# Fewer filler products, full rows, reordered transfers and moved VectorE, GpSimd and ScalarE steps in a gated Mamba / FFN / attention / MoE block on eight cores

**Profiler page.** One profiled execution on the slowest core, in us unless ns is written; L12 is line 12 of the kernel. 1 busy time (PEld: TensorE's weight loads), 2 busy tenths in 40 slices (PEclk: granted clock), 3 DMA queues, 4 the chain that ended last, 5 costly groups with the idle time before them and its releaser, 6 DMA issues.

```text
span 99.3 us, 1952 instructions; the slowest of 8 cores (98.8 to 99.5 us)
## 1 busy us (share of the span) xinstructions
PE 91.2 (92%) x722; PEld 75.8 (76%) x722; DVE 58.6 (59%) x119; ACT 60.6 (61%) x147; POOL 50.8 (51%) x68
## 2 busy tenths in 40 slices
PE   5999998899999999789999899867999999999980
PEld 4777776688988997578999899556998656777860
DVE  1008489999997999499942604792295584302110
ACT  0517998999999999659854337016856424415400
POOL 7100799998999859899999770810000200000000
PEclk9999999999999999999999999999999999999999
DMA  2979922699999999960000000000000000000001
GB/s 49 301 194 316 307 107 73 212 342 276 310 327 313 330 330 322 364 226 12 0 0 0 7 0 0 0 0 7 0 7 0 0 0 0 0 0 0 0 0 53
DMA packets 2936, 11.87 MB, mean 119 GB/s; under 512 B 344, under 2 KB 872, under 8 KB 2544
## 3 DMA queue, kind: packets, MB, share of 16 engines
q1 hardware_dynamic: 2624, 11.41, 36.4%
q10 hardware_dynamic: 304, 0.35, 1.1%
HBM read 11.62 MB, written 0.14 MB: 118 GB/s over the span
## 4 chain that ended last, share of the span: by engine, by line
PE 66%; POOL 17%; DVE 6%; issue 5%; ACT 3%; DVEq 0%; POOLq 0%
PE ps L1203 12%; PE ps L1191 6%; POOL diag L418 6%; PE ps L1044 6%; PE ps L925 5%; PE ps L1035 4%; PE ps L1137 4%; PE ps L1016 4%; POOL pb L375 4%; PE ps L1062 3%; PE ps L1125 2%; DVE mxf L822 2%; PE ps L1144 2%; POOL sp_m L364 2%; PE ps L1094 2%
## 5 line engine op out<-in xcount | busy, mean ns | idle before, releaser
L768 DVE TENSOR_TENSOR_SCAN hb<-dA,ps 128x512 f32<-128x512 f32 x15 | 17.5, 1208 | 1.2 <-PE ps L1016 0.6
L1016 PEld LDWEIGHTS ps<-diag,duT 128*128 128x128 f32 x96 | 12.2, 192 | 1.6 <-ACT duT L609 0.7
L605 ACT ACTIVATE dA<-dt_sb,negA 128x255 f32<-128x255 f32 x30 | 13.1, 500 | 0.2 <-DVE hb L768 0.2
L1203 PE MATMUL ps<-w13s,bT 128*128 128x352 f32 (+1 forms) x40 | 13.0, 465 | 0.0
L1016 PE MATMUL ps<-diag,duT 128*128 128x128 f32 x96 | 12.4, 276 | 0.5 <-ACT duT L609 0.5
L375 POOL TENSOR_TENSOR pb<-hb,csb 128x256 f32<-128x256 f32 x15 | 10.7, 734 | 1.5 <-DVE hb L768 1.4
L1203 PEld LDWEIGHTS ps<-w13s,bT 128*128 128x128 f32 x40 | 7.2, 190 | 3.6 <-DVE xmean L899 0.5
L339 POOL TENSOR_SCALAR mags<-mags 128x512 f32<-128x512 f32 x4 | 6.0, 1488 | 7.6 <-ACT mags L638 7.6
L1035 PE MATMUL ps<-pb,cst 128*128 128x256 f32 x32 | 9.4, 387 | 0.0
L589 ACT ACTIVATE raw_gu<-ps,r 128x176 f32<-128x176 f32 x10 | 4.1, 407 | 7.9 <-PE ps L1203 7.9
L876 DVE SCALAR_TENSOR_TENSOR csb<-ps,rt,raw_gu 128x176 f32<-128x176 f32 x8 | 3.1, 398 | 7.3 <-ACT raw_gu L589 7.3
(11 more groups left out here) (232 smaller groups left out, 200.3 us busy)
## 6 DMA issues: line engine op xcount, KB each, us to landing
w13s<-in_w SPq DMA_DIRECT2D x2, 1764.0 KB, 18.5
w2s<-in_w SPq DMA_DIRECT2D x1, 1792.0 KB, 25.1
raw_gu<-in_w_gu SPq DMA_DIRECT2D x3, 512.0 KB, 9.1
raw_dn<-in_w_dn SPq DMA_DIRECT2D x1, 768.0 KB, 10.7
csb<-c_rows SPq DMA_DIRECT2D x1, 704.0 KB, 7.6
wo<-in_w_o SPq DMA_DIRECT2D x1, 512.0 KB, 11.6
con<-in_cons SPq DMA_DIRECT2D x1, 406.0 KB, 9.2
csb<-c_rows SPq DMA_DIRECT2D x1, 320.0 KB, 5.7
```

What stands on the lines that cost most here:

```text
L605: a.activation(dA[:, n % 3, e, 1:L], dt_sb[:, e, 1:L], ACT.Exp, scale=negA[:, e, n:n + 1]).then_inc(sem["dA"], 1)
L768: v.tensor_tensor_scan(flat(hb[:, n % 3]), flat(dA[:, n % 3]), ps[:, input_bank(n), :], 0.0, ALU.mult, ALU.add).then_inc(sem["h"], 1)
L1016: mm = pe.matmul(to, duT[:, t, e * P:e * P + P], diag[:, t, DIAG.index(n), :], start=True, stop=True)
L1203: mm = pe.matmul(ps[:, GB[g % NG], 0:w], bT[:, k, :], w13s[:, k, o:o + w], start=(k == 0), stop=(k == K2 - 1))
```

**Starting point.**

- median of 3 runs: 103.22 us (101.6 to 104.56)
- profiled execution: 101.39 us, span 99.5 us on the slowest core, 98.8 to 99.5 on the eight
- granted TensorE clock, mean by core: 0.999 to 1.0
- busy: PE 91.2 us, ACT 60.6, DVE 58.6, POOL 50.8
- chain that ended last: PE 66%, POOL 17%, DVE 6%, issue 5%, ACT 3%
- DMA: 11.87 MB, of them 11.41 on the SyncE queue

**Reference program.**

```python
x = x + tanh(g_xattn[0]) * mamba(ctx, layernorm(x))   # 16-state selective scan over ctx, gate silu(z)
x = x + tanh(g_ffn[0])   * ffn_fp8(layernorm(x))      # gate, up, down weights rounded to float8_e4m3
x = x + tanh(g_xattn[1]) * attention(layernorm(x), ctx)  # 16 heads, 240 + 16 keys
x = x + tanh(g_ffn[1])   * moe(layernorm(x))          # 8 experts, top 2, and a shared one

# mamba, the part that the change touches
x = silu(conv1d(in_proj(hidden)) + conv_b)
dt_low, Bm, Cm = split(x_proj(x))
dt = softplus(dt_proj(dt_low) + dt_b);  A = -exp(A_log)
state = state * exp(dt * A) + (dt * x) * B;  y = sum_n state * C    # for each of 256 steps
y = (y + D * x) * silu(z)
```

**Change tried.**

- TensorE's fillers ahead of the first projection go from five of 256 columns and one of 128 to two and two; those ahead of the product that needs the convolution go from four of 128 to two.
- The tile of the step-size weights has 128 rows instead of 8, of which GpSimd zeroes all and a transfer fills 8.
- The small constants and the keys load by the SyncE queue instead of ScalarE's, in another order; the gate and up weights load as 512, 1536 and 1024 columns instead of three times 1024.
- The skip term D * x is formed by VectorE in the head instead of by ScalarE in the scan, and is the first, not a late, term in its PSUM bank.
- The last rounding step of piece 0 moves on GpSimd from the head into the scan. The first rounding step of piece 6 moves from the scan to behind it, and its magnitude on ScalarE later too.
- State 11 becomes a scaled state, so GpSimd builds one diagonal fewer in each half.
- ScalarE's exp of A_log moves from ahead of the softplus terms to behind them.

```diff
@@ -30,7 +30,7 @@
-DIAG_G = (1, 2, 3, 4), (6, 8), (10, 11, 12), (13, 14, 15)
+DIAG_G = (1, 2, 3, 4), (6, 8), (10, 12), (13, 14, 15)
 DIAG = DIAG_G[0] + DIAG_G[1] + DIAG_G[2] + DIAG_G[3]
@@ -61,10 +61,10 @@
 GU_N, DN_N = MF * K2 * 2 * P, MF * D
-QW = GU_N // 3
 QP = 512
+GU_AT = 0, QP, 4 * QP, GU_N
 GU_PIECES, DN_PIECES = GU_N // QP, DN_N // QP
-PIECES = [(f"wgu{i * QP // QW}", i * QP) for i in range(GU_PIECES)] + [("wdn", i * QP) for i in range(DN_PIECES)]
+PIECES = [(f"wgu{0 if i < 1 else 1 if i < 4 else 2}", i * QP) for i in range(GU_PIECES)] + [("wdn", i * QP) for i in range(DN_PIECES)]
 QUANT = len(PIECES)
@@ -118,7 +118,8 @@
         wB = cst[:, C_WB:C_WB + K2 * NS].rearrange("p (k c) -> p k c", k=K2)
-        dtws = sb("dtws", [DTR, 2 * D])
+        dtws = sb("dtws", [P, 2 * D])
         wc = sb("wc", [P, K2, 2 * P])
@@ -271,7 +272,7 @@
         def scaled_du(n):
-            return (sp[:, 0], sp[:, 1], sp[:, 2])[SCALED.index(n)]
+            return sp[:, SCALED.index(n) % 3]
@@ -309,11 +310,11 @@
             def gate_up(i):
-                return f"wgu{i}", raw_gu[:, i * QW:i * QW + QW], w_gu[:, i * QW:i * QW + QW]
+                return f"wgu{i}", raw_gu[:, GU_AT[i]:GU_AT[i + 1]], w_gu[:, GU_AT[i]:GU_AT[i + 1]]
             def load(name, dst, src):
                 s.dma_start(dst, src).then_inc(came[name], 16)
-            for name, dst, src in (("start", st_in[:, :], start), gate_up(0), ("wkv", wkv[:, :], w_kv), ("wkvd", wkvd[:, :], w_kvd), ("xz", xzs[:, :, :], xz),
-                                   ("cons", con[:, :], cons), ("wq", wqT[:, :, :], w_q), gate_up(1)):
+            for name, dst, src in (("start", st_in[:, :], start), ("small", cst[:, :], small_c), gate_up(0), ("xz", xzs[:, :, :], xz),
+                                   ("keys", kin[:, :, :], keysT), ("wkv", wkv[:, :], w_kv), ("wkvd", wkvd[:, :], w_kvd), ("cons", con[:, :], cons), ("wq", wqT[:, :, :], w_q), gate_up(1)):
                 load(name, dst, src)
@@ -350,6 +351,7 @@
                 yield 0
+                g.memset(dtws[:, :], 0.0).then_inc(sem["pool_const"], 1)
                 g.memset(mhalf[:, :], -0.5).then_inc(sem["pool_const"], 1)
@@ -362,7 +364,6 @@
                     g.tensor_scalar(sp_m[:, e, :], sp_x[:, e, :], SMALL, None, ALU.is_gt).then_inc(sem["sp_mask"], 1)
-                rounding_step(0, 2)
                 for i in range(3):
@@ -376,8 +377,7 @@
                 g.wait_ge(sem["p_last"], 1)
-                rounding_step(6, 1)
-                rounding_step(6, 2)
+                rounded(6)
                 rounded(7)
@@ -430,7 +430,7 @@
                 yield T["scan"] + T["d"] * 2.5 + 1
-                g.wait_ge(sem["pool_const"], 1)
+                g.wait_ge(sem["pool_const"], 2)
                 g.wait_ge(sem["zstat"], 4)
@@ -447,8 +447,8 @@
             def pieces():
-                yield T["scan"] + T["d"] * 12.2 + 1
-                rounding_step(6, 0)
+                yield T["scan"] + T["d"] * 9.2 + 1
+                rounding_step(0, 2)
@@ -468,8 +468,8 @@
                 yield 0
-                for name, dst, src in (("small", cst[:, :], small_c), ("dtw", dtws[:, :], dtw), ("keys", kin[:, :, :], keysT)):
-                    a.dma_start(dst, src).then_inc(came[name], 16)
+                a.wait_ge(sem["pool_const"], 1)
+                a.dma_start(dtws[0:DTR, :], dtw).then_inc(came["dtw"], 16)
                 a.preload_act_table_set("silu_and_others")
@@ -484,13 +484,13 @@
                 a.preload_act_table_set("natural_log_exp_and_others")
-                al = vec[:, V_AL:V_AL + 2 * NS].rearrange("p (a n) -> p a n", a=2)
-                a.activation(negA[:, :, :], al, ACT.Exp).then_inc(sem["act_const"], 1)
                 softplus_terms(0)
                 softplus_terms(1)
+                al = vec[:, V_AL:V_AL + 2 * NS].rearrange("p (a n) -> p a n", a=2)
+                a.activation(negA[:, :, :], al, ACT.Exp).then_inc(sem["act_const"], 1)
@@ -642,6 +642,9 @@
                 a.wait_ge(sem["duT"], 2)
+                if SCALED.index(n) >= 3:
+                    a.wait_ge(sem["dbu"], SCALED[SCALED.index(n) - 3])
                 for t in range(T2):
@@ -652,7 +655,7 @@
                 magnitude(2)
-                yield at(12.3)
+                yield at(NS + 0.1)
                 magnitude(6)
@@ -680,11 +683,6 @@
-            def constants():
-                yield T["scan"] + T["d"] * 12.7
-                for e in range(2):
-                    a.activation(ud[:, e, :], u_sb[:, e, L - OWN:], ACT.Copy, scale=vec[:, V_D + e:V_D + e + 1]).then_inc(sem["ud"], 1)
             def keys():
@@ -696,7 +694,7 @@
-            together(main(), magnitudes(), gate_of_z(), constants(), keys())
+            together(main(), magnitudes(), gate_of_z(), keys())
@@ -722,6 +720,10 @@
                         tap(e, s)
+                for e in range(2):
+                    v.wait_ge(sem["u"], e + 1)
+                    v.tensor_scalar(ud[:, e, :], u_sb[:, e, L - OWN:], vec[:, V_D + e:V_D + e + 1], None, ALU.mult).then_inc(sem["ud"], 1)
                 for e in range(2):
@@ -942,8 +944,8 @@
                 pe.wait_ge(sem["zero"], 1)
-                keep_up(7, 5, D)
-                keep_up(7, 1)
+                keep_up(7, 2, D)
+                keep_up(7, 2)
                 loaded(pe, "start")
@@ -954,7 +956,7 @@
                     pe.matmul(ps[:, DTP[e], 0:L], ident, vec[:, V_DTB + e:V_DTB + e + 1].to_broadcast([P, L]), start=True, stop=False)
-                keep_up(7, 4)
+                keep_up(7, 2)
                 pe.wait_ge(sem["setup"], 1)
@@ -1020,19 +1022,20 @@
                         if k == NS - 3:
-                            pe.wait_ge(sem["ud"], 2)
-                            pe.matmul(ps[:, YB, 0:D], ident, flat(ud), start=False, stop=False)
                                 pe.matmul(ps[:, X1C[c], 0:P], cNJ, xT[:, 1 - c, :], start=False, stop=False)
+                        if k == 0:
+                            pe.wait_ge(sem["ud"], 2)
+                            pe.matmul(ps[:, YB, 0:D], ident, flat(ud), start=True, stop=False)
                         if k == NS - 1:
                             pe.wait_ge(sem["p"], k + 1)
-                        pe.matmul(ps[:, YB, 0:D], ident, flat(pb[:, k % PBS]), start=(k == 0), stop=(k == NS - 1)).then_inc(sem["yacc"], 1)
+                        pe.matmul(ps[:, YB, 0:D], ident, flat(pb[:, k % PBS]), start=False, stop=(k == NS - 1)).then_inc(sem["yacc"], 1)
                 yield T["y"] + 1
```

**After the run.** Run time went up by 2.8%.

The changed kernel takes 104.64 us (median of 4 runs, 104.36 to 105.15) against 102.72 us for the kernel before in the same comparison: a ratio of 1.0275, 95% interval 1.0212 to 1.0338. It is slower, outside the range 100.2 to 103.0. A ratio leaves out executions over 1.5% above their kernel's fastest, so where a fall of the clock lengthens some executions of a kernel it is left out with them (the median keeps them), and where it lengthens all, as here, it stays in.

A forecast was written before the change was run, and what follows sets the result against it. The prediction took TensorE's fillers to bound the head: 1.5 us gained there, perhaps 0.5 in the scan, 0.5 given back by piece 6's late step; in sum 1.4 us off 103.22, so 101.8 us, range 100.2 to 103.0.

The forecast's parts named there:

- The projection starts 2.1 us earlier, and 1.5 us of it arrive at the second silu: Head: fewer TensorE fillers start the first projection about 2.1 us earlier; 1.5 us counted at the second silu, before at 10.77.
- The chain through the rows of C moves by as much: Head into scan: the chain through C's rows starts some 1.5 us earlier, its spread load taking 6.04 us either way.
- a tenth or two: Transfers ahead of C's spread load: carrying the same bytes, they may cost it a tenth or two of a us.
- Perhaps 0.5 us of [TensorE's shorter work in the scan] shows: Scan: TensorE sheds the skip term's 0.43 us and half of state 11's input; perhaps 0.5 us shows.
- Piece 6's first step behind the scan gives 0.5 us back: GpSimd behind the scan: about 1.5 us more, last rounding near 53.3 us, down product wanting it at 52.7 to 53.3; loses 0.5.
- The strongest way to end slower: Head: fewer fillers delay TensorE's full pace, doubling the head's products, and decays are held up; about 104.0 us; slower by over 2% 0.09.
- The decays held up by state 11: Scan, part of the slower case of about 104.0 us: ScalarE's added scaling for state 11 holds the decays up.

**Why the prediction was wrong.**

The forecast was 1.4 us faster; the kernel came out 2.75% slower (1.0275, interval 1.0212 to 1.0338).

The step that failed is what was to remain of the head's gain: of 1.5 us at the second silu, 1.4 were to be left at the end, and 0.2 were left at the FFN's first gate product (45.30 us for 45.54, medians of eight cores).

**The main cause** of what every core then lost is two side effects of the edits. A rounding step of weight piece 6 (of nine, counted from 0), moved behind the scan, makes the last piece of the down weights late for the FFN. And there are twelve TensorE instructions fewer (eight of the fillers, four by state 11), with which the last instruction fetch came beside the store of the output on three of eight cores. Cores whose clock stayed full went from a mean span of 98.8 us to 100.1; with the piece's step put back and twelve TensorE instructions added elsewhere, the few fillers being kept, they were back at 99.0, and the ratio fell from 1.0275 to 1.0059 (0.9995 to 1.0123). That ratio leaves out seven of twelve executions, of 105.4 to 106.7 us, in which the added instructions went with longer falls of the clock. With the step and the old fillers put back it was 1.0066 (1.0018 to 1.0113), over all of ten executions. On top of that, in each of the changed kernel's four executions at least one core had a fall of its clock in attention, which cost 2.0 us where it was traced; that is seen, and its frequency is not explained.

- **"The projection starts 2.1 us earlier, and 1.5 us of it arrive at the second silu": held, and was undersized.** The silu started at 8.83 instead of 10.77 us, 1.94 earlier, and the first scan product 1.92 earlier (16.94 against 18.86; these and the times below are of the slowest core of each trace, where no median is named).
- **"The chain through the rows of C moves by as much": failed.** The sum gave the loads ahead of it "a tenth or two". The write of C's rows was issued 2.06 us earlier, at 12.01 us, but took 3.20 us instead of 1.39: it shares a queue with 768 KB of gate and up weights that landed at 15.0. The spread load was issued at 15.22 instead of 15.47 us. The same bytes ahead do not mean the same wait: what counts is when they are through, and that did not come earlier (14.1 us before, 15.0 now). The Trainium skill, in "DMA: Bandwidth & Descriptors", section "Queues, rings and completion order", says that each DMA engine takes the descriptors of one ring in their order; the trace agrees, the write having landed 0.2 us after the load that was queued ahead of it. So of 1.9 us gained in the head 0.2 passed this point: GpSimd's first product by C started at 21.04 instead of 21.26 us by the median of the eight cores. (The slowest cores, with 21.06 against 21.64, flatter the change: the slowest core before had its rows later than any other of the eight.)
- **"Perhaps 0.5 us of [TensorE's shorter work in the scan] shows": failed, and with the wrong sign.** From the scan's first product to the FFN's first gate product the kernel before took 26.6 us where C's rows came in time, the changed one 27.1 (on two of eight cores; on the other six the late rows hide it). VectorE waited 0.73 us for ScalarE's decays and 0.82 us for GpSimd, where it had waited 0.64 before, and its last block of scans started 0.8 us later against the first product. State 11 gives ScalarE a scaling more, and the last rounding step of weight piece 0 (1.29 us) now stands between GpSimd's products there; which of them costs it was not tested.
- **"Piece 6's first step behind the scan gives 0.5 us back": the mechanism held, its size and the balance did not.** The last piece was done at 53.17 us, 53.3 having been forecast. From the first gate product to x2, the state behind the FFN, the kernel took 9.6 us instead of 8.8, so the step cost 0.8. And the forecast set it against 0.5 us won in the scan and a head gain that should remain on top. With 0.2 left, x2 was ready 0.5 us later than before (medians). Undoing this step alone took the ratio from 1.0275 to 1.0170.
- **The fetch at the end was in no term.** With twelve TensorE instructions fewer (710 for 722) the last 16 KB fetch, 0.9 to 1.5 us long, fell at the store on three of eight cores, and the wait for the store there was 2.3 to 2.6 us instead of 1.4. The kernel before, given the same filler columns in four products instead of ten, had this on five of eight cores and a ratio of 1.0088 (1.0035 to 1.0141), though not a column of work had changed. The profile does not name the engine that a fetch serves; that it moves with TensorE's instructions is read from these runs. The slowest of eight cores sets the time, so if three in eight are struck as in the one traced, I estimate that some core is in nearly every execution. The Trainium skill ("DMA: Bandwidth & Descriptors", "Queues, rings and completion order") says that a DMA engine goes round its queue rows one whole packet at a time; the trace agrees, with one engine's share of the store held up behind one 16 KB packet while the other fifteen finished.
- **The strongest way to end slower was well timed (104.0 us) for the wrong reason.** It had TensorE come to its full pace late, doubling the head's products. It came early: the step-size product took 1.03 us on the slowest core for 1.12 before. (The decays held up by state 11, which it named too, may be the 0.73 us above.) The same few fillers on the kernel before, without the full rows and the new order, did bring a slow head on four of eight cores, three with products at half pace (2.07 us) and one with a granted clock of 0.50 from 8.1 to 11.5 us, and the ratio was 1.0252 (1.017 to 1.0335). What lengthened the slowest core was a fall at 63.3 us, in attention: the granted clock went from 1.0 to 0.50, its lower level of 1.2 GHz, for seven microseconds and cost 2.0 us.

**What stays open** is why that fall came so often. A clock mean of 0.966 or 0.967, which goes with a fall of that length, was on some core in each of four executions of the changed kernel, and a mean of 0.966 or less in 14 of 44 of the kernel before. Where it comes is clear: in every trace but that of the run with the one-column products moved, the clock in attention went down 1.2 to 2.5 us after the start of the scores' first product, behind sixteen products of one column and among products of 32 rows; the kernel before has the same instructions there. The moment differs from core to core against the program; the Trainium skill ("TensorE: Matmul & The Clock Gate", "What's actually happening") says that the monitor's windows run on without regard to a kernel's start, with which this agrees. Neither side effect is needed for it: with the piece mended 7 of 24 cores fell, and with the old fillers back 22 of 32, against 15 of 32 in the changed kernel and 86 of 352 before. Of the 3.1 us by which the slowest core is longer than before on average (102.92 against 99.86), 1.3 are in the mean of the cores with a full clock, and the two side effects account for 1.1 of them; the other 1.8 I put down to these falls, and to their meeting a late store on the same core, as on the slowest one that was traced. That is argued, not shown by a run of its own, and part of it is the choice of executions: the 99.86 is over 29 executions with one such fall among them, and over all 44 of the kernel before but the one of 118.89 us it is 100.5. With the old fillers back three of four executions had such a fall, but no late store in the one that was traced, and the slowest core ended at 101.3. With both side effects undone by the old fillers and the piece's step, a fall of this length came in two of ten executions only; whether that is the edits' doing or chance four executions cannot say.

**What to carry to other kernels.**

A wait that is shortened pays only as far as the next thing that did not move: follow the gain to a write that queues behind loads, or to a piece that is due at a fixed time, before it is booked. An edit that takes instructions out of an engine can move its later instruction fetches; look in the trace at where the last one stands against the final store, before and after. On eight cores, judge a change by the spread of the cores as well: with full fillers the cores of the kernel before lay between 98.8 and 99.5 us, with few between 97.1 and 102.2, and an event that strikes one core in three sets the time.

**What the runs showed of the hardware.**

- The last 16 KB instruction fetch, which moved when TensorE's program lost twelve instructions, took 0.9 to 1.5 us on one DMA engine and, where it met a 128 KB store, lengthened the wait for it from 1.4 to 2.2 to 3.1 us, in every trace where the two met.
- With the first transfer queued together with others on two queues, one core had it only at 6.22 us, and with too few fillers its TensorE took 2.07 us for each of the head's three groups of four products, until 12.3 us, for 1.13 us in the two behind the projection before, while the profile gave a granted clock of 1.00.
- One-column products put into TensorE's waits in attention came with far longer falls of the clock, to means of 0.931 to 0.935 in 9 of 16 executions. No trace of such an execution was taken, so how they arise is open.
